# Local attention layers: masks added on VectorE, the softmax difference on GpSimd, roots by logarithm and Newton steps

**Profile.** One profiled execution on the slowest core, in us unless ns is written; L12 is line 12 of the kernel. 1 busy time (PEld: TensorE's weight loads), 2 busy tenths in 40 slices (PEclk: granted clock), 3 DMA queues, 4 the chain that ended last, 5 costly groups with the idle time before them and its releaser, 6 DMA issues.

```text
span 3257.4 us, 122555 instructions
## 1 busy us (share of the span) xinstructions
PE 2989.6 (92%) x53463; PEld 2278.3 (70%) x53463; DVE 2433.3 (75%) x3495; ACT 2033.3 (62%) x2669; POOL 2283.7 (70%) x1528
## 2 busy tenths in 40 slices
PE   4389999999999999994999999999999999999998
PEld 2267777777777777772677777777777777777776
DVE  4777777777777777734878778787877878787775
ACT  2345555555555555552677777777777777777775
POOL 1635555555555454306999999999999999999995
PEclk8589999999999999997999999999999999999999
DMA  5544445444444444404322233223223322322221
GB/s 116 101 80 86 77 84 88 85 79 86 81 83 84 78 84 84 84 5 124 82 64 63 69 79 83 59 68 96 66 67 81 83 58 69 94 68 67 68 76 45
DMA packets 253990, 251.90 MB, mean 77 GB/s; under 512 B 81999, under 2 KB 198624, under 8 KB 253328
## 3 DMA queue, kind: packets, MB, share of 16 engines
q1 hardware_dynamic: 251776, 243.67, 35.4%
q10 hardware_dynamic: 1680, 0.40, 0.1%
HBM read 96.22 MB, written 40.37 MB: 42 GB/s over the span
## 4 chain that ended last, share of the span: by engine, by line
PE 38%; ACT 8%; issue 4%; DVE 1%; POOL 1%; SPq 0%; DMA 0%; ACTq 0%; DVEq 0%; POOLq 0%
PE R L1235 11%; PE R L1242 10%; PE R L1345 5%; PE R L1259 5%; PE R L1333 4%; ACT kT L1364 3%; ACT sq L1376 3%; ACT kT L1369 2%; PE psB L1314 2%; PE R L1255 1%; PE psA L1308 0%; DVE mx L1513 0%; DVE ssq L1538 0%; DVE k L1504 0%; DMA xs_f<-xm 0%
## 5 line engine op out<-in xcount | busy, mean ns | idle before, releaser
L660 ACT ACTIVATE prob<-psS 128x1024 f32<-128x1024 f32 x512 | 524.0, 1024 | 598.7 <-PE psS L537 591.2
L824 DVE TENSOR_TENSOR colmax<-psS,colmax 128x1024 f32<-128x1024 f32 x480 | 587.3, 1224 | 309.1 <-PE psS L537 307.9
L537 PE MATMUL psS<-diag,pst 128*128 128x64 bf16 x16384 | 585.9, 195 | 26.6 <-issue 26.4
L1235 PE MATMUL R<-wqkv,xsT 128*128 128x512 f32 x1152 | 573.2, 620 | 37.1 <-ACT sq L1376 31.3
L537 PEld LDWEIGHTS psS<-diag,pst 128*128 128x128 f16 x16384 | 519.1, 99 | 87.3 <-issue 33.9
L529 PE MATMUL psS<-qst,kst 48*128 48x128 bf16 (+1 forms) x8192 | 382.0, 221 | 125.6 <-DMA pst<-p_parts 89.9
L758 POOL TENSOR_TENSOR rel<-rel,rec 128x1024 f32<-128x1024 f32 x64 | 151.7, 2370 | 484.7 <-DVE rec L837 484.7
L1364 ACT ACTIVATE kT<-R 64x1024 f32<-64x1024 f32 x192 | 195.7, 1019 | 423.7 <-PE R L1242 422.6
L529 PEld LDWEIGHTS psS<-qst,kst 48*128 48x128 bf16 (+1 forms) x8192 | 236.1, 95 | 282.4 <-issue 173.0
L1235 PEld LDWEIGHTS R<-wqkv,xsT 128*128 128x128 f32 x1152 | 196.9, 190 | 227.4 <-issue 159.6
L571 PE MATMUL psO<-prob,v 128*9 128x128 f32 x8192 | 326.6, 275 | 12.6 <-issue 11.3
(11 more groups left out here) (190 smaller groups left out, 6076.2 us busy)
## 6 DMA issues: line engine op xcount, KB each, us to landing
v<-vs SPq DMA_DIRECT2D x576, 128.0 KB, 2.4
pst<-p_parts SPq DMA_DIRECT2D x512, 128.0 KB, 4.9
p_parts<-stage SPq DMA_DIRECT2D x64, 512.0 KB, 3.0
v<-vs SPq DMA_DIRECT2D x384, 64.0 KB, 2.0
wqkv<-in_L_ffn_Wqkv SPq DMA_DIRECT2D x18, 512.0 KB
q_stack<-qpart SPq DMA_DIRECT2D x6, 512.0 KB
qst<-q_stack SPq DMA_DIRECT2D x32, 96.0 KB, 5.4
wo<-in_L_ffn_Wo SPq DMA_DIRECT2D x6, 512.0 KB
```

What stands on the lines that cost most here:

```text
L537: last = pe.matmul(o, pst[:, par, g, P * jb:P * (jb + 1)], diag[:, par, g, h0:h0 + HH // 2, :], start=False, stop=(g == NG - 1), skip_grou ...
L660: act.activation(prob[:, st % 2, :], psS[:, slot_of("b", st)].rearrange("p a b -> p (a b)"), ACT.Exp)\
L824: dve.tensor_tensor(dst, src, dst, ALU.max).then_inc(a_read, 1)
L1235: last = pe.matmul(R[slot[kind, n]][:, c, :], xsT[:, n % 3, :], w[:, INNER * which + 512 * c:INNER * which + 512 * (c + 1)], start=True, s ...
```

**Timings so far.**

- median of 3 runs: 3246.62 us (3246.05 to 3249.65)
- profiled execution: 3259.23 us, span 3257.4 us
- PE busy: 2989.6 us, 92%
- DVE busy: 2433.3 us, 75%
- POOL busy: 2283.7 us, 70%
- ACT busy: 2033.3 us, 62%
- granted TensorE clock: 0.972 of full speed

**Reference program.**

```python
def attn_layer(x, Wqkv, qs, ksc, Wo):            # 16 heads of 64
    q, k, v = jnp.split(x @ Wqkv, 3, -1)          # then split into heads
    q = l2norm(q) * qs                            # t / max(norm(t), 1e-12), each head
    k = l2norm(k) * ksc
    q = q * cos * scale + rotate_half(q) * sin * scale
    k = k * cos / scale + rotate_half(k) * sin / scale
    # each window of 32 queries sees its own and the preceding 32 keys
    mask = (it < jb) | (it > jb + w) | (jb == -1)
    sim = einsum('bhwie,bhwje->bhwij', bq, bk2) * 8.0
    sim = where(mask, -finfo.max, sim)
    out = einsum('bhwij,bhwje->bhwie', softmax(sim, -1), bv2)
    return out @ Wo
def ffn_layer(x, g, bln, W1, b1, W2, b2):
    a, gate = split((layernorm(x) * g + bln) @ W1 + b1)
    return a * gelu(gate) @ W2 + b2
for i in range(6):
    x = attn_layer(shift_tokens(x), ...) + x
    x = ffn_layer(shift_tokens(x), ...) + x
```

**Modification.** On VectorE the mask is added to the scores on their way out of PSUM, and the maximum is taken from the sum; GpSimd subtracts it. The score products no longer accumulate onto mask products. ScalarE takes a logarithm and an exponential of both sums of squares at once, and GpSimd makes one Newton step of it in four small operations. Two table preloads are put into ScalarE's step. Other operations change their place: TensorE turns `xn` behind the scores and `xa` at the step's end, ScalarE squares Q before it copies the carries, VectorE makes `x2` ahead of `ssq` and `xn` ahead of `ot`.

```diff
 TensorE
-                        for half in range(2):
-                            pe.matmul(R[slot["S", n]][:, half, :], identb[:], mk.unsqueeze(1).broadcast_to([P, PAIRS, 2 * WIN]),
-                                      start=True, stop=False, skip_group_check=True)
...
-                                                 start=False, stop=True, skip_group_check=True)
+                                                 start=True, stop=True, skip_group_check=True)
                         last.then_inc(m["s_done"], 1)
+                    (turn of xn, from behind the output projection)
...
+                    (turn of xa, from ahead of the w2 products to the end of the step)
 ScalarE
+                    n = s
+                    if has(n):
+                        act.wait_ge(m["tq_done"], n + 1)
+                        if n > 0:
+                            act.wait_ge(m["ssqk_done"], n)
+                        act.activation(sq[:], flat[slot["Q", n]], ACT.Square).then_inc(m["sqq_done"], 1)
+                    n = s - 1
                         (the carries of kT; the square stood behind them)
...
+                    n = s       (behind the copy to otT)
+                    if has(n):
+                        act.wait_ge(m["clamp_done"], n + 1)
+                        act.activation(logs[:], ssq[:].rearrange("p a h -> p (a h)"), ACT.Ln).then_inc(m["log_done"], 1)
+                        act.wait_ge(m["log_done"], n + 1)
+                        if n > 1:
+                            act.wait_ge(m["scaled_done"], n - 1)
+                        act.activation(rn[:, n % 2].rearrange("p a h -> p (a h)"), logs[:], ACT.Exp, scale=-0.5)\
+                           .then_inc(m["root_done"], 1)
                     n = s - 5
                     if has(n):
+                        act.preload_act_table(ACT.Gelu)
                         act.wait_ge(m["h_done"], n + 1)
...
+                    act.preload_act_table_set("natural_log_exp_and_others")     (end of the step)
 GpSimd
-                def root(i, n, dst, summed, clamped, done):
-                    pool.wait_ge(m[summed], n + 1)
-                    pool.tensor_scalar(ssq[:, i, :], ssq[:, i, :], 1e-24, None, ALU.max).then_inc(m[clamped], 1)
-                    pool.wait_ge(m[clamped], n + 1)
-                    pool.tensor_tensor(dst, ssq[:, i, :], half1[:], ALU.pow).then_inc(m[done], 1)
...
+                        pool.wait_ge(m["mx_done"], n + 1)
+                        p = pr[:, n % 2].rearrange("p i a k -> p (i a) k")
+                        pool.tensor_tensor(p, p, mx[:].unsqueeze(2).broadcast_to([P, LH, 2 * WIN]), ALU.subtract)\
+                            .then_inc(m["sub_done"], 1)
                         pool.wait_ge(m["sub_done"], n + 1)
+                        pool.wait_ge(m["rn_done"], n + 1)
                         (the product of pr with the root, as before)
...
+                        pool.tensor_scalar(x, x, 1e-24, None, ALU.max).then_inc(m["clamp_done"], 1)
...
+                        pool.wait_ge(m["root_done"], n + 1)
+                        pool.tensor_tensor(t, x, y, ALU.mult).then_inc(m["newton_done"], 1)
+                        pool.tensor_tensor(t, t, y, ALU.mult).then_inc(m["newton_done"], 1)
+                        pool.tensor_scalar(t, t, -0.5, 1.5, ALU.mult, ALU.add).then_inc(m["newton_done"], 1)
+                        pool.tensor_tensor(y, y, t, ALU.mult).then_inc(m["rn_done"], 1)
 VectorE
-                        dve.tensor_reduce(mx[:], scores, AX.X, ALU.max).then_inc(m["mx_done"], 1)
-                        dve.tensor_tensor(pr[:, n % 2].rearrange("p i a k -> p (i a) k"), scores,
-                                          mx[:].unsqueeze(2).broadcast_to([P, LH, 2 * WIN]), ALU.subtract)\
-                           .then_inc(m["sub_done"], 1)
+                        allowed = mask32[:, 0 if n % NB == 0 else 1, :].unsqueeze(1).broadcast_to([P, LH, 2 * WIN])
+                        dve.tensor_tensor(p, scores, allowed, ALU.add).then_inc(m["masked_done"], 1)
+                        dve.tensor_reduce(mx[:], p, AX.X, ALU.max).then_inc(m["mx_done"], 1)
```

More of the change, by code:

```diff
@@ L1073, in local_layers @@
         mask32 = sb("mask32", [P, 2, 2 * WIN])
-        mask = sb("mask", [P, 2, 2 * WIN], BF16)
         ident = sb("ident2", [P, P])
-        identb = sb("identb", [P, P], BF16)
         xsT = sb("xsT", [P, 3, P])
@@ L1085, in local_layers @@
         ssq = sb("ssq", [P, 2, LH])
-        rnq = sb("rnq", [P, 2, LH])
-        rnk = sb("rnk", [P, LH])
+        rn = sb("rn", [P, 2, 2, LH])
+        newton = sb("newton", [P, 2 * LH])
+        logs = sb("logs", [P, 2 * LH])
         kn = sb("kn", [P, INNER])
@@ L1120, in local_layers @@
         names = """init_dma init_dve init_pool w_dma xT_done xT_ready q_done k_done v_done sqq_done sqk_done tq_done tk_done
-            ssqq_done ssqk_done clampq_done clampk_done rnq_done rnk_done q_added k_added kn_done qT_done kT_done qT_ready
-            kT_ready s_done mx_done sub_done scaled_done exp_done sum_done rden_done pT_done pT_ready pv2_done o_ready
+            ssqq_done ssqk_done clamp_done log_done root_done newton_done rn_done q_added k_added kn_done qT_done kT_done qT_ready
+            kT_ready s_done masked_done mx_done sub_done scaled_done exp_done sum_done rden_done pT_done pT_ready pv2_done o_ready
             oT_done oT_ready wo_done x2_done st_done lnv_done eps_done rstd_done xn_done xnT_done xnT_ready h_done
@@ L1199, in _ @@
                 dve.memset(xm[:, 0, :], 0.0)
-                dve.tensor_copy(identb[:], ident[:])
-                dve.tensor_copy(mask[:], mask32[:])
                 dve.wait_ge(m["init_pool"], 8)
@@ L1215, in local_layers @@
         earlier = {t: turns[i - 3] for i, t in enumerate(turns) if i >= 3}
-        read_by = {"S": "sub_done", "Q": "sqq_done", "kT": "kT_ready", "K": "sqk_done", "V": "v_ready", "qT": "qT_ready",
+        read_by = {"S": "masked_done", "Q": "sqq_done", "kT": "kT_ready", "K": "sqk_done", "V": "v_ready", "qT": "qT_ready",
                    "pT": "pT_ready", "oT": "oT_ready", "h": "g_done", "O": "o_ready"}
@@ L1252, in _ @@
                         o = flat[slot["S", n]]
-                        mk = mask[:, 0 if n % NB == 0 else 1, :]
-                        for half in range(2):
-                            pe.matmul(R[slot["S", n]][:, half, :], identb[:], mk.unsqueeze(1).broadcast_to([P, PAIRS, 2 * WIN]),
-                                      start=True, stop=False, skip_group_check=True)
                         for i in range(PAIRS):
@@ L1260, in _ @@
                                                  kT[:, par, i, :, WIN * w:WIN * (w + 2)],
-                                                 start=False, stop=True, skip_group_check=True)
+                                                 start=True, stop=True, skip_group_check=True)
                         last.then_inc(m["s_done"], 1)
+                    n = s - 5
+                    if has(n):
+                        pe.wait_ge(m["xn_done"], n + 1)
+                        if n > 1:
+                            pe.wait_ge(m["x3_done"], n - 1)
+                        pe.transpose(psB[:, 0:P], xn[:], ident[:]).then_inc(m["xnT_done"], 1)
                     n = s
@@ L1286, in _ @@
                         last.then_inc(m["wo_done"], 1)
[L1287 to L1292, removed]
                     n = s
@@ L1301, in _ @@
                         turn("qT", n, q1[:, n % 2, :], "qT_done")
[L1302 to L1308, removed]
                     n = s - 6
@@ L1347, in _ @@
                         last.then_inc(m["pv2_done"], 1)
+                    n = s + 1
+                    if has(n):
+                        if n >= NB:
+                            pe.wait_ge(m["x3_done"], n - NB + 1)
+                        if n > 4:
+                            pe.wait_ge(m["x2_done"], n - 4)
+                        pe.transpose(psA[:, 0:P], xa[:, n % NB, :], ident[:]).then_inc(m["xT_done"], 1)
             @block.scalar
@@ L1364, in _ @@
                             act.activation(kT[r, par, :, hp, WIN:WIN + P], keys[r], ACT.Copy)
+                    n = s
+                    if has(n):
+                        act.wait_ge(m["tq_done"], n + 1)
[3 more added lines that the diff above has]
+                    n = s - 1
+                    if has(n):
+                        par = n % 2
+                        keys = flat[slot["kT", n]].rearrange("p (a b) -> p a b", b=P)
                         for hp in range(2):
@@ L1370, in _ @@
                         last.then_inc(m["kT_ready"], 1)
[L1371 to L1376, removed]
                     n = s - 2
@@ L1428, in _ @@
                         act.activation(xsT[high, (n + 1) % 3, 0:1], carry, ACT.Copy).then_inc(m["xT_ready"], 1)
+                    act.preload_act_table_set("natural_log_exp_and_others")
             @block.gpsimd
             def _(pool):
-                def root(i, n, dst, summed, clamped, done):
```

(117 more changed lines are left out.)

**Outcome.** Change in run time: -1.1%.

The changed kernel takes 3214.15 us (median of 4 runs, 3206.12 to 3220.90) against 3248.14 us before in the same comparison (4 runs): ratio 0.9891, 95% interval 0.9871 to 0.9911. It is faster by 34 us (1.1%), a little less than half of the 72 us that were forecast (84 less 12).

The account below looks back on a forecast made before the run. TensorE was taken to bound the local layers: 0.87 us a step over 96 tiles, 84 us at the most, so 3246.6 - 84 + 12 for tight hand-overs, about 3175 us; range 3157 to 3220 us.

Parts of the forecast that it names:

- 72 us that were forecast: Whole kernel: 84 us at the most from 96 local tiles, less about 12 us for tight hand-overs.
- TensorE bounds the local layers: Local layers: mask products (0.54 us) and wait for Q's square (0.33 us) lie on the path, 0.87 us a step.
- Nearly all of the chain before is TensorE's own products: Local tile step of 17.83 us: TensorE's products fill the chain, with one stop, ahead of the V projection.
- The other engines follow at about 17 us: Local step: GpSimd, VectorE and ScalarE keep up at about 17 us with their changed work.
- GELU, which should end before `ot`: ScalarE in a local step: about 0.5 us added ahead of GELU just fits, as GELU ended 0.9 us before `ot`.
- 12 us for hand-overs that become tight: Whole kernel: about 12 us taken off the gain for hand-overs between engines that become tight.
- the forecast's ceiling: Local layers: 0.87 us a step over 96 tiles, 84 us at the most.
- GpSimd is relieved by about 2 us a step: GpSimd: loses two powers of 2.93 us, gains a 1.90 us difference and four Newton operations, even at 0.5 us each.
- The strongest way to a slower kernel: ScalarE: two 1.28 us table loads make GELU 2 us late, step about 18.4 us, 3300 us; slower in all 0.09.

**Why the gain was smaller than predicted.**

The range was 3157 to 3220 us and the forecast 3175 us; 3214 us lies in the range, but the gain is 34 us instead of 72. That the range holds it is luck: no term of the prediction leads there.

- *TensorE bounds the local layers, and the mask products (0.54 us) and the wait for the square of Q (0.33 us a step on average) lie on its path, so a step falls by 0.87 us.* Both went, and a step fell by 0.61 us, from 17.83 to 17.22 us. That TensorE stays the bound is the step that failed. The main cause of the measured gain is the removal of the mask products: with them put back alone the kernel took 3249.5 us against 3253.9 us before, a ratio of 0.9985 (0.9969 to 1.0002), and a step 17.64 us. The main cause of the missing part is a circle through VectorE and ScalarE: scores, mask addition, maximum, two rotations, `x2` (the stream behind the attention), sum of squares of Q, square of K, and only then may the turn of the softmax (`pr`) have its PSUM buffer. With 0.60 us of rotation left out on VectorE the step fell to 16.77 us; with 0.11 us more on TensorE it stayed at 17.21 us.
- *Nearly all of the chain before is TensorE's own products.* It was less than that. From 2012.99 to 2016.95, 3.96 of the 17.83 us, the chain of the kernel before ran through ScalarE, over the copies of the keys and the square of Q, between the two rows below. TensorE had other products to do meanwhile and stood still for 0.28 us only, but the V projection could not start earlier for all that:

```profile
2012.11 0.89 PE R L1242 x8
...
2016.95 1.98 PE R L1235 x4
```

- *The other engines follow at about 17 us, since each has enough spare time.* The sums were right: VectorE is busy for 14.17 us of a step, ScalarE 13.71, GpSimd 13.51. But spare time of each engine doesn't bound a circle in which they wait for one another through a buffer. The prediction looked at one such place, GELU, which should end before `ot` (the products with V over their sum); it did, at 2067.03 and 2067.55. It didn't look at the square of K, which stands last before the PSUM ring goes on. Two of the new orders lengthen this circle by rows: `x2` ahead of the sum of squares (0.20 us) and the turn of `xa` between the products with V and the scores (0.26 us). They weren't tried alone.
- *12 us for hand-overs that become tight.* This was the mis-sized term: 46 us were lost. Against the 84 us of the forecast's ceiling, the circle took 0.26 us a step, 25 us; the steps around weight loads (in each layer from the second to the fifth the next layer's weights are loaded during three steps) 11 us; the fill of the pipeline, its last step and its end 10 us. In these steps the three DMA issues that fetch the shifted `x2` for the layer norm come behind 3 to 4 us of weight issues in SyncE's queue, and were held up by them or took longer. With the weight loads issued behind them these steps lost 4.4 us instead of 11.5. Before the change the fetches were late too, but that cost 0.2 us in all; which of the new orders makes it cost 11 us stays open, and the old order of the layer norm alone still lost 8.3 us.
- *GpSimd is relieved by about 2 us a step.* It fell from 16.69 to 13.51 us of a step, 3.2 us; the four Newton operations take 0.22 to 0.26 us each, less than the 0.5 us assumed.
- *The strongest way to a slower kernel was a table load of 1.28 us for the logarithm and one for the exponential.* It did not come: an ordinary step has two table loads of 1283 ns, as before, now one at its end and one ahead of GELU.

**What to carry to other kernels.**

Before an engine is called the bound after a change, follow one buffer of the ring around: who must have read it, what that reader waits for, and how long the whole circle is. Sums of busy time don't show it, and a modelled busy row hides the wait. When a result is made earlier, look also at the queue that sends it on. SyncE sent its transfers in program order here, and weight issues ahead of the urgent fetch held it up by 1.0 to 2.0 us in 7 of 12 steps, where before the change it had been 0.5 to 1.3 us in 4.

**What the hardware showed beyond that.**

A lower granted clock made late data dearer. In one step of the changed kernel TensorE waited 2.01 us, until 2487.63, for VectorE's last operation of the feed-forward part, which stood behind a layer norm whose data came late. Then its granted clock was 0.50, 1.2 GHz instead of 2.4, for 3.41 us. The row gives the window, its length, the busy us of PE, PEld, DVE, ACT and POOL, the granted clock, the DMA share and GB/s:

```profile
2488.46:2491.87 3.41, 3.41 (x11) 2.08 (x10) 2.65 (x4) 0.00 (x0) 1.90 (x1) 0.50 0.78 162
```

That step took 1.8 us longer than an ordinary one. The kernel with one more turn on TensorE had three such stretches, each in a step of 19.0 us instead of 17.2, so 5.4 of the 14.0 us that it lost around weight loads.

A lone turn of 128 columns on TensorE costs 0.11 us from start to start where it stood before the change, between the turns of q and the last products of the feed-forward part, but 0.26 us between the products with V and the scores. There its weight load starts together with it (2066.18) and that of the first score product only at 2066.44, so neither is hidden.

`xn`, the layer norm's `tensor_scalar` of VectorE on data in SBUF, takes 0.33 us; where GpSimd's product `kn` (the normalised keys) ran beside it, it took up to 1.93 us and ended 0.08 us after `kn` (2488.95 and 2488.87 in the kernel with the old order of the layer norm, over 0.5 us in 7 of 96 tiles there; in 5 of 96 before the change, in none after it). The Trainium skill, page "SBUF — State Buffer", section "Who interferes with whom", says that a `tensor_scalar` can take the port pair that VectorE shares with GpSimd and that the later of the two then waits for the whole instruction. The trace agrees.
